# VectorE multiplies gate and linear side itself, GpSimd weighs the sigmoid

### What is the reference?

```python
def swiglu(h):
    g = jnp.minimum(h[..., ::2], LIMIT)
    l = jnp.clip(h[..., 1::2], -LIMIT, LIMIT)
    return g * jax.nn.sigmoid(ALPHA * g) * (l + 1.0)
...
h1 = jnp.einsum('td,efd->etf', xt, w1) + b1[:, None, :]
h3 = jnp.einsum('td,efd->etf', xt, w3) + b3[:, None, :]
a = swiglu(h1 * h3)
y = jnp.einsum('etf,edf->etd', a, w2) + b2[:, None, :]
routed = jnp.einsum('te,etd->td', cw, y)      # cw: weight of expert e for token t
sh = swiglu((xt @ sw1.T + sb1) * (xt @ sw3.T + sb3))
shared = sh @ sw2.T + sb2
return (routed + shared).reshape(inp_shape)
```

### Which lines change?

VectorE multiplies the limited gate by pl + 1 at once, without the weight, and so waits for no result of GpSimd other than the release of the buffer X. GpSimd multiplies the sigmoid by the expert's weight (in place), and then the two products with one another. In the very last step VectorE does the weighing too, as an added multiplication. The rounds of newton are placed one step earlier in GpSimd's order.

```diff
-    ... NEWTON_BY ... (11, 12, 13)
+    ... NEWTON_BY ... (10, 11, 12)
@@ SyncE: cwB load of the next weights
-                        sp.wait_ge(x_ready, x_before(c, n))
+                        sp.wait_ge(sgw_ready, x_before(c, n))
@@ GpSimd
-            def expert(c, n):
-                if n > 0:
-                    pool.wait_ge(gm_ready, k + 1)
-                    pool.wait_ge(cwB_in[r], ...)
-                    if later(k - R + 1):
-                        pool.wait_ge(a_ready, k - R + 1)
-                    pool.tensor_tensor(X[r], pg[r], cwB[:, r, :], ALU.mult).then_inc(x_ready, 1)
+            def weigh_sigmoid(c, n):
+                pool.wait_ge(sg_ready, NX * c + n + 1)
+                pool.wait_ge(cwB_in[r], ...)
+                pool.tensor_tensor(sg[r], sg[r], cwB[:, r, :], ALU.mult).then_inc(sgw_ready, 1)

             def gate(c, n):
-                pool.wait_ge(yx_ready, k + 1)
-                pool.wait_ge(sg_ready, k + 1)
+                if n > 0:
+                    pool.wait_ge(sgw_ready, NE * c + n)
+                else:
+                    pool.wait_ge(sg_ready, k + 1)
+                pool.wait_ge(gl_ready, k + 1)
                 if later(k - R + 1):
                     pool.wait_ge(w2_mm, k - R + 1)
                 pool.tensor_tensor(av[r], X[r], sg[r], ALU.mult).then_inc(a_ready, 1)

             for c in range(NC):
                 for n in range(NX):
-                    if n > 0 or c > 0:
-                        gate(c, n - 1) if n > 0 else gate(c - 1, NX - 1)
-                    expert(c, n)
+                    if (c, n) != (NC - 1, NX - 1):
+                        if n > 0:
+                            weigh_sigmoid(c, n)
+                        gate(c, n)
                     for k in range(3):
                         if NX * c + n == NEWTON_BY[k]:
                             newton(2, k)
@@ VectorE, chunk: pg
-                    if later(x_before(c, n)):
-                        dve.wait_ge(x_ready, x_before(c, n))
@@ VectorE, weighted
                 dve.wait_ge(lc_ready, k + 1)
-                if n > 0:
-                    dve.wait_ge(x_ready, NE * c + n)
-                else:
-                    if later(k - R + 1):
-                        dve.wait_ge(a_ready, k - R + 1)
-                dve.scalar_tensor_tensor(out=X[r], in0=pl[r], scalar=1.0, in1=X[r] if n > 0 else pg[r],
-                                       op0=ALU.add, op1=ALU.mult).then_inc(yx_ready, 1)
+                dve.wait_ge(gm_ready, k + 1)
+                if later(k - R + 1):
+                    dve.wait_ge(a_ready, k - R + 1)
+                dve.scalar_tensor_tensor(out=X[r], in0=pl[r], scalar=1.0, in1=pg[r], op0=ALU.add, op1=ALU.mult)\
+                   .then_inc(gl_ready, 1)
@@ VectorE, behind the last step
-            dve.wait_ge(yx_ready, NX * NC)
+            dve.wait_ge(gl_ready, NX * NC)
+            dve.wait_ge(cwB_in[r], ...)
+            dve.tensor_tensor(X[r], X[r], cwB[:, r, :], ALU.mult).then_inc(last_x_ready, 1)
+            dve.wait_ge(last_x_ready, 1)
             dve.wait_ge(sg_ready, NX * NC)
             dve.wait_ge(w2_mm, NX * NC - R)
             dve.tensor_tensor(av[(NX - 1) % R], X[(NX - 1) % R], sg[(NX - 1) % R], ALU.mult)\
```

More of the change, by code:

```diff
@@ L75, in block_kernel @@
     OT_BY, DIV_BY, CT_BY, CT_OUT_BY = 3, 3, 10, 10
-    OUT_BY, RES_BY, ST2_BY, VARC_BY, NEWTON_BY, XN2_BY = 13, 13, (9, 15), 17, (11, 12, 13), 30
+    OUT_BY, RES_BY, ST2_BY, VARC_BY, NEWTON_BY, XN2_BY = 13, 13, (9, 15), 17, (10, 11, 12), 30
     X2T_BY, H2_BY, H2L_BY, GATE_BY, LOG_BY, GEXP_BY = 33, (35, 36), 38, 39, 39, 41
@@ L278, in block_kernel @@
         sg_ready = sem("sg_ready")
-        x_ready = sem("x_ready")
-        yx_ready = sem("yx_ready")
+        sgw_ready = sem("sgw_ready")
+        gl_ready = sem("gl_ready")
         a_ready = sem("a_ready")
+        last_x_ready = sem("last_x_ready")
         last_a_ready = sem("last_a_ready")
@@ L529, in _, with gate @@
             pool.wait_ge(pv_mm, G * NB)
-            def expert(c, n):
+            def weigh_sigmoid(c, n):
+                r = n % R
+                pool.wait_ge(sg_ready, NX * c + n + 1)
+                pool.wait_ge(cwB_in[r], DMA * (len(range(r or R, NX, R)) * c + len(range(r or R, n + 1, R))))
+                pool.tensor_tensor(sg[r], sg[r], cwB[:, r, :], ALU.mult).then_inc(sgw_ready, 1)
+            def gate(c, n):
                 r = n % R
@@ L534, in expert @@
                 if n > 0:
-                    pool.wait_ge(gm_ready, k + 1)
-                    pool.wait_ge(cwB_in[r], DMA * (len(range(r or R, NX, R)) * c + len(range(r or R, n + 1, R))))
-                    if later(k - R + 1):
-                        pool.wait_ge(a_ready, k - R + 1)
-                    pool.tensor_tensor(X[r], pg[r], cwB[:, r, :], ALU.mult).then_inc(x_ready, 1)
-            def gate(c, n):
-                r = n % R
-                k = NX * c + n
-                pool.wait_ge(yx_ready, k + 1)
-                pool.wait_ge(sg_ready, k + 1)
+                    pool.wait_ge(sgw_ready, NE * c + n)
+                else:
+                    pool.wait_ge(sg_ready, k + 1)
+                pool.wait_ge(gl_ready, k + 1)
                 if later(k - R + 1):
@@ L1143, in _ @@
             weighted(NC - 1, NX - 1)
-            dve.wait_ge(yx_ready, NX * NC)
+            r = (NX - 1) % R
+            dve.wait_ge(gl_ready, NX * NC)
+            dve.wait_ge(cwB_in[r], DMA * len(range(r or R, NX, R)) * NC)
+            dve.tensor_tensor(X[r], X[r], cwB[:, r, :], ALU.mult).then_inc(last_x_ready, 1)
+            dve.wait_ge(last_x_ready, 1)
             dve.wait_ge(sg_ready, NX * NC)
```

### Where does the old version spend its time?

The page is one execution under the profiler, slowest core; times in us unless marked ns, Lnnn a source line. Parts: engine busy times, 40 slices in busy tenths (PEclk is TensorE's granted clock), DMA queues, the critical chain, the costliest instruction groups (busy, mean ns, idle before and its releaser), DMA issues.

```text
span 340.4 us, 6309 instructions
## 1 busy us (share of the span) xinstructions
PE 308.3 (91%) x1884; PEld 223.3 (66%) x1884; DVE 283.3 (83%) x562; ACT 215.4 (63%) x403; POOL 206.6 (61%) x295
## 2 busy tenths in 40 slices
PE   1786998989999999989999999999999989999973
PEld 1655775777767776766766767766767646776731
DVE  6689787888888888888738799998799999999981
ACT  4635877887878788876665745554665833463531
POOL 2175557474746758478690477648966735757670
PEclk9969999999999999999999999999999997999995
DMA  6910000200000000000000411011224213122200
GB/s 174 323 63 3 5 2 5 65 2 4 4 2 5 2 2 2 1 4 3 4 2 0 125 66 62 34 62 62 62 66 92 62 35 92 33 77 78 94 0 31
DMA packets 9435, 15.39 MB, mean 45 GB/s; under 512 B 3096, under 2 KB 3616, under 8 KB 9280
## 3 DMA queue, kind: packets, MB, share of 16 engines
q1 hardware_dynamic: 9264, 14.80, 14.4%
q10 hardware_dynamic: 144, 0.26, 0.3%
HBM read 13.67 MB, written 1.12 MB: 43 GB/s over the span
## 4 chain that ended last, share of the span: by engine, by line
PE 49%; DVE 25%; issue 10%; POOL 8%; ACT 4%; DMA 2%; SPq 1%; POOLq 1%; ACTq 0%; DVEq 0%
PE bank L1251 8%; PE bank L1223 8%; PE bank L1157 6%; PE bank L1159 6%; PE bank L1158 6%; PE bank L1235 5%; DVE M L877 5%; PE bank L1434 4%; DVE F L1081 3%; DVE F L1089 3%; DVE F L1129 3%; POOL F L539 2%; POOL F L548 2%; DMA xs<-in_x 2%; DVE F L1092 1%
## 5 line engine op out<-in xcount | busy, mean ns | idle before, releaser
L877 DVE TENSOR_REDUCE M<-bank 128x2 f32<-128x512 f32 x128 | 85.8, 683 | 19.9 <-PE bank L1223 19.2
L627 ACT ACTIVATE F<-bank 128x512 f32<-128x512 f32 x128 | 73.6, 599 | 10.5 <-PE bank L1235 8.8
L548 POOL TENSOR_TENSOR F<-F 128x512 f32<-128x512 f32 x35 | 46.1, 1316 | 55.1 <-DVE F L1129 41.6
L1223 PE MATMUL bank<-Kx,Qst 128*128 128x512 f32 x128 | 59.8, 469 | 6.7 <-DVE M L877 6.4
L743 ACT ACTIVATE F<-bank,b 128x512 f32<-128x512 f32 x36 | 24.8, 689 | 52.9 <-PE bank L1159 52.9
L1235 PE MATMUL bank<-Qst,Kx 128*128 128x256 f32 x256 | 51.9, 285 | 0.0
L1235 PEld LDWEIGHTS bank<-Qst,Kx 128*128 128x128 f32 x256 | 46.9, 189 | 5.7 <-ACT F L627 0.6
L539 POOL TENSOR_TENSOR F<-F,cwB 128x512 f32<-128x512 f32 x32 | 46.9, 1466 | 0.0
L458 POOL TENSOR_SCALAR Kx<-stage,cols 128x256 fp32r<-128x256 f32 x96 | 45.3, 491 | 0.0
L455 POOL TENSOR_TENSOR Qst<-stage,zcol 128x256 fp32r<-128x256 f32 x24 | 14.7, 614 | 44.3 <-DVE stage L860 44.3
L1434 PE MATMUL bank<-F,w 128*128 128x512 f32 x72 | 38.7, 621 | 3.1 <-DVE F L1148 1.8
(11 more groups left out here) (144 smaller groups left out, 626.0 us busy)
## 6 DMA issues: line engine op xcount, KB each, us to landing
cwB<-cw_scratch SPq DMA_DIRECT2D x32, 256.0 KB, 3.1
F<-in_w SPq DMA_DIRECT2D x1, 2304.0 KB, 9.9
Qst<-mhl SPq DMA_DIRECT2D x64, 4.0 KB
out_y<-ga_b SPq DMA_DIRECT2D x4, 256.0 KB, 3.4
xs<-in_x SPq DMA_DIRECT2D x3, 256.0 KB, 5.3
w<-in_w SPq DMA_DIRECT2D x1, 576.0 KB, 10.8
ga_b<-ga_scratch SPq DMA_DIRECT2D x1, 512.0 KB, 4.8
xs<-in_x ACTq DMA_DIRECT2D x1, 256.0 KB, 3.9
```

Source lines behind the costliest of these rows:

```text
L548: pool.tensor_tensor(av[r], X[r], sg[r], ALU.mult).then_inc(a_ready, 1)
L627: act.activation(pt[i % PE_RING], bank[ST_BANK + i % 2][:], ACT.Exp, scale=SCALE)\
L877: dve.tensor_reduce(out=M[:, par, i % 2, 2 * (i // 2):2 * (i // 2) + 2], in_=bank[S_BANK + i % 2][:].rearrange("p (a k) -> p a k", a=2), a ...
L1223: pe.matmul(bank[S_BANK + i % 2][:], Qst[par][:, g, qt * P:(qt + 1) * P], Kx[:, par, 2 * pair:2 * pair + 2, :].rearrange("p a b -> p (a b) ...
```

### How long did it take before?

| | |
|---|---|
| median of 3 runs | 341.45 us (341.22 to 344.01) |
| profiled execution | 342.21 us, span 340.4 us |
| PE busy | 308.3 us (91%) |
| DVE busy | 283.3 us (83%) |
| ACT busy | 215.4 us (63%) |
| POOL busy | 206.6 us (61%) |
| mean granted TensorE clock | 0.974 of full |

### What happened to the run time?

Slower: a run takes 0.55% more time than it did.

The changed kernel takes 343.41 us (median of 20 runs, 342.25 to 344.68) against 341.65 us before (20 runs, 340.0 to 344.4): a ratio of 1.0055, 95% interval 1.0041 to 1.0069. It is slower by about half a per cent, where 339.8 us were forecast with a range of 338.2 to 341.4 us. The profiled execution took 343.88 us, its span is 342.1 us.

The account below looks back on a forecast made before the run. VectorE and TensorE were taken as almost level in the expert stage, with room on GpSimd. From 341.45 us, 1.2 us (Newton stretch) and 0.5 us (last step) were subtracted: about 339.8 us, range 338.2 to 341.4 us.

Parts of the forecast that it names:

- in a steady step the pace stays the same: Expert stage, steady steps: passes per engine and their order beside GpSimd's work unchanged, so the same pace was expected.
- That VectorE's wait goes: Expert stage: VectorE's wait for GpSimd's weighted gate, 5.0 us in all, is removed; 1.23 us of it in the last step.
- 1.2 us counted: Newton-round stretch, 237 to 248 us: about 1.2 us gained of 3.8 us of wait, as TensorE would then set the pace.
- the rival that was named: Newton rounds: GpSimd falls behind, second-layer matmuls wait, TensorE loses 3.8 us, giving 345.2 us; slower by over 1%: chance 0.06.
- That GpSimd's two multiplications are as before: Expert stage: GpSimd still does two multiplications of the same size in a step, before 1.32 and 1.47 us.
- The last step: Last expert step: VectorE drops a 1.23 us wait but adds a multiplication of about 0.69 us, gaining about 0.5 us.

### Why was the prediction wrong?

The forecast was 339.8 us, a little faster than before, with a range of 338.2 to 341.4 us; the kernel takes 343.41 us against 341.65 us (ratio 1.0055, 1.0041 to 1.0069).

**The step that failed** is the sentence that in a steady step the pace stays the same, since the passes of VectorE and the work of GpSimd beside them keep their order. In a quiet step, in which VectorE has no pass of other work, the passes kept their order; the waits did not. GpSimd's last multiplication waited for VectorE's product first and the sigmoid second; in the change it waits for the weighted sigmoid first and the product second. With the product second the multiplication mostly starts 0.81 to 0.82 us after the start of the product, with the product first 0.76 us, in all eight kernels that were measured. VectorE's limiting of pl begins inside that multiplication and in nearly every such step of the eight kernels ends 0.27 to 0.29 us after it, so each delay reaches VectorE: 1.01 in place of 0.97 us, and a quiet step of 3.73 to 3.74 in place of 3.68 to 3.69 us. **This is the main cause of the measured loss**: with these two waits put back in order, and nothing else, the changed kernel took 341.60 us (ratio to before 1.0001, 0.9986 to 1.0016), and turning the same two waits in the kernel before, with nothing else of the change, made it slower by 0.85% (344.62 us).

By the profiles of the changed kernel with and without the order put right, 22 of its steps are 0.04 to 0.07 us shorter with it, 1.2 us together. The expert stage up to the first pass of its last step is 0.9 us shorter in all, and what follows that pass 0.2 us. The medians differ by 1.8 us, and the rest goes with TensorE's granted clock, which differs from execution to execution. Where its mean was 0.972 to 0.975 of full, the middle time was 342.0 us before (14 executions), 343.1 us with the change (8) and 341.9 us with the order put right (3): at the same clock the change costs 1.1 us, and the order of waits gives all of it back. In the profiled executions the clocks differed in the first 40 us, ahead of the experts (0.91 before, 0.87 with the change, 0.83 with the order put right). Whether the change has a part in its lower clock (0.971 in the mean of its 20 executions, 0.976 in 39 of the kernel before) was not shown. Of the 0.85% that the turned order cost the kernel before, 1.1 us come from one step in which a limiting pass of VectorE fell just behind a GpSimd pass. Why the second place in the order costs 0.05 us was not tried.

**That VectorE's wait goes** held: 5.0 us of idle time ahead of the product became none, and from VectorE's first pass of step 11 to that of step 16 (of 0 to 35), where GpSimd does the Newton rounds, the kernel takes 19.58 in place of 21.37 us, a gain of 1.8 us against 1.2 us counted. What was missed is that most of it is given back at once. GpSimd, no longer waited for, ran its multiplications into VectorE's product, which took 1.78 us in place of 0.68 us twice. In step 15 that hold of 1.1 us stands where a wait of 1.26 us was; in step 16 it is new, and steps 16 and 17 together lost 1.5 us (8.84 against 7.34 us; 8.45 us with the waits in order). Without the Newton rounds, with the waits in order, no product was that long, yet the whole stayed at a ratio of 1.0001: the time came back as longer limiting passes. Of the rival that was named, GpSimd falling behind until the second layer waits, only the first half is seen: between 236 and 256 us the trace shows neither a matmul nor a weight load of TensorE waiting for GpSimd. The hold fell on VectorE.

**That GpSimd's two multiplications are as before** missed another thing: before, the weighing of the gate could start as soon as the gate was limited, while the weighing of the sigmoid waits for ScalarE. In some steps it now starts shortly ahead of VectorE's limiting of the next gate, which took 1.33 and 1.05 us in two of the last steps instead of 0.43 us. With a weighing made from the gate, equally long, and the waits in order, these two passes took 0.73 and 0.61 us and the kernel took 340.54 us (0.9965, 0.9944 to 0.9986), some 0.8 to 1.2 us less than with the order of waits alone. So what is left of the gain of the removed wait and the cost of the late weighing cancel, and the order of waits is what is left as the loss.

**The last step**, 0.5 us: VectorE's last multiplication starts 5.25 us after the first pass of step 35, before 5.69 us, so 0.44 us were gained. Of these 0.28 us were lost again in TensorE's last pair of matmuls. The last two pairs of second-layer matmuls in the kernel before (timeline):

```profile
330.01 1.13 PE L1434 MATMUL bank<-F,w 128*128 128x512 f32 x2 [1.33 <-POOL F L548]
...
332.94 1.80 PE L1434 MATMUL bank<-F,w 128*128 128x512 f32 x2 [1.81 <-DVE F L1148]
```

and after the change:

```profile
331.84 2.08 PE L1435 MATMUL bank<-F,w 128*128 128x512 f32 x2 [2.44 <-POOL F L548]
...
334.30 2.08 PE L1435 MATMUL bank<-F,w 128*128 128x512 f32 x2 [0.39 <-DVE F L1149]
```

The granted clock of these four stretches (the third column from the end, behind the busy times) is 1.00 and 0.59 of full before, and 0.50 twice after, which is the 1.2 GHz level. Before:

```profile
330.00:331.20 1.20, 1.13 (x2) 0.30 (x2) 0.24 (x1) 0.00 (x0) 1.20 (x1) 1.00 0.00 0
332.90:334.80 1.90, 1.80 (x2) 0.30 (x2) 0.00 (x0) 0.02 (x1) 0.00 (x0) 0.59 0.00 0
```

After:

```profile
331.80:334.00 2.20, 2.08 (x2) 0.50 (x2) 2.10 (x4) 0.00 (x0) 0.00 (x0) 0.50 0.00 0
334.30:336.40 2.10, 2.07 (x2) 0.50 (x2) 0.00 (x0) 0.00 (x0) 0.00 (x0) 0.50 0.00 0
```

TensorE had been idle for 2.44 us ahead of the first pair, before the change 1.33 us, and the last pair took 2.08 in place of 1.80 us. From the first pass of step 35 to the end it is 13.80 us after and 13.89 us before: 0.09 us are left of the 0.5 us counted.

### What carries over to other kernels?

An engine with a low busy share can still set another's pace: before moving or retiming a GpSimd operation that reads SBUF, list which VectorE passes between SBUF tiles it will lie beside, since here those that began behind it ended after it, while passes that read PSUM kept their 0.74 us. A wait that looks like lost time may be what keeps two engines apart, so count what starts when it is gone. And where an instruction waits for several semaphores, keep the order of the waits in an edit, or test it by itself: in this kernel two swapped lines were worth half a per cent.

### What did the runs show of the hardware?

- The place of the blocking wait mattered: GpSimd's multiplication mostly started 0.76 us after the start of VectorE's product where that product was the first of its three waits, and 0.81 to 0.82 us where it was the second, in four kernels each.
- A limiting pass of VectorE that began inside a GpSimd multiplication mostly ended 0.27 to 0.29 us after it, in all eight kernels, however long it had been held.
- GpSimd was held too: in the kernel before, its multiplications of 128x512 with two different input tiles took 1.45 us and more, mostly up to 1.48 us, where a VectorE pass between SBUF tiles was still under way at their start (34 of them), and 1.26 to 1.31 us where none was (33). With one tile for both inputs the two times were mostly 1.22 and 1.04 us.
- A start 0.02 us ahead of a GpSimd multiplication or 0.01 us behind it decided whether the same limiting pass of VectorE took 0.43 or 1.57 us.
